# Macaron block with a routed feed-forward: expert rows written straight into per-expert DRAM regions with running ranks

## The edit

Each expert owns a fixed region of `slot_rows` in DRAM, 4096 + 128 rows long. Counts of picks run on from pair to pair, so a pair's places are known when its logits are. GpSimd scatters each normalised tile twice, once per pick, into the regions (64 indirect DMAs in each feed-forward), with the token number and the row's experts behind the 128 values (132 wide, 528 bytes). After the last pair only counts are left to be turned into a list of tiles; SyncE clears the rows behind each region's end, then loads each slot tile as one plain block. Results of both feed-forwards are scattered to row order, with targets that VectorE computes from what came with the rows; the attention stage loads them plainly. The one-hot table, `norm_rows`, the gathers and the index copies are gone. Each pair gains eight VectorE operations and eight small matmuls; the memsets called `carry_wait` go; most loops over pairs and GpSimd's over slot tiles are unrolled.

```diff
-            def route_rows(f):          # picks, ranks and the one-hot table for all pairs at once
...
+            def take_top(f, b):
+                wait_step(dve, prep[f]["logits_ready"], b)
+                for t in range(PAIR):
+                    tile = b.c * PAIR + t
+                    last = nc.vector.max(top_values[:, tile, :], logits[:, tile, :])
+                last.then_inc(prep[f]["top_ready"], 1)
+            def take_index(f, b):
...
+                    last = nc.vector.max_index(sent[:, tile, INDEX_AT:].bitcast(U32), top_values[:, tile, :],
+                                               logits[:, tile, :])
+            def mark_picks(f, b):       # counted[:, b, 1:, :] = column == index, one operation
+            def count_picks(f, b):      # counted[:, b + 1, 0, :] = sum of counted[:, b, :, :], one operation
+            def weigh_ranks(f, b):      # ranked = (ranks + shift) * picks, one operation
+            def take_places(f, b):      # place_i = sum over experts of ranked, one operation
...
+            def rank_picks(f, b):
+                wait_step(pe, prep[f]["picks_ready"], b)
...
+                for t in range(PAIR):
+                    out_tile = out_ps[:, t * TOP_K * EXPERTS:(t + 1) * TOP_K * EXPERTS]
+                    for k in range(TOP_K):
+                        nc.tensor.matmul(out_tile, before_bf[:, :], for_both(marked[:, t, k, :]),
+                                         start=k == 0, stop=False)
+                    for earlier in range(1 + t * TOP_K):
+                        last = nc.tensor.matmul(out_tile, ones_bf[:, :], for_both(counted[:, b.c, earlier, :]),
+                                                start=False, stop=earlier == t * TOP_K)
+                last.then_inc(prep[f]["ranks_ps"], 1)
...
-            def gather_step(j):         # index copy and gather
-            def gather_scatter_step(j): # index copy, gather of tile j, scatter of tile j - 7
-            def gather_back(b):         # 4 gathers a pair
+            def scatter_pair(f, b):
+                pool.wait_ge(prep[f]["place_ready"], b.c + 1)
+                pool.wait_ge(prep[f]["norm_ready"], b.c + 1)
                 for t in range(PAIR):
                     for k in range(TOP_K):
+                        tile = b.c * PAIR + t
+                        n = tile * TOP_K + k
                         nc.gpsimd.indirect_dma_start(
+                            out=slot_rows,
+                            out_offset=bass.IndirectOffsetOnAxis(ap=place_i[:, n:n + 1].bitcast(U32), axis=0),
+                            in_=sent[:, tile, 0:ROW_WIDTH], in_offset=None).then_inc(scattered[f], 16)
+            def scatter_result(f, j):
+                wait_step(pool, expert[f]["target_ready"], j)
+                wait_step(pool, expert[f]["result_ready"], j)
+                nc.gpsimd.indirect_dma_start(
+                    out=pick_rows,
+                    out_offset=bass.IndirectOffsetOnAxis(ap=target_i[:, j.slot(4):j.slot(4) + 1].bitcast(U32), axis=0),
+                    in_=result[:, j.slot(4), :], in_offset=None, bounds_check=TOP_K * ROWS - 1,
+                    oob_is_err=False).then_inc(result_stored[f][j.slot(4)], 16)
+            for f in range(2):
+                for b in range(PAIRS):
+                    scatter_pair(f, Step(b))
+                for j in range(SLOT_TILES):
+                    scatter_result(f, Step(j))
...
+            def load_tile(f, j):
+                at = row(j)
+                wait_step(sp, expert[f]["got_t_ps"], j.after(-4))
+                wait_step(sp, expert[f]["token_ready"], j.after(-4))
+                sp.dma_start(got[:, j.slot(4), :], slot_rows[bass.ds(at, TILE), :]).then_inc(gathered[f][j.slot(4)], 16)
+            def load_tiles(f):
+                rows.clear()
+                clear_ends(f)           # 8 stores of 128 zero rows, one behind each region's end
+                sp.wait_ge(route[f]["ends_cleared"], EXPERTS * 16)
+                sp.wait_ge(route[f]["rows_ready"], 1)
+                sp.wait_ge(scattered[f], PICKS * 16)
+                run_steps(sp, SLOT_TILES, 4, 0, 0, lambda j: load_tile(f, j), group=lambda first: load_rows(first, 4))
+                for s in range(4):
+                    sp.wait_ge(result_stored[f][s], len(range(s, SLOT_TILES, 4)) * 16)
...
+            def load_back(b):
+                wait_step(sp, comb[0]["added"], b.after(-4), PAIR)
+                sp.dma_start(back[:, b.slot(4), :, :, :].rearrange("p t k d -> p (t k d)"), back_rows(b.c, 1))\
+                  .then_inc(back_loaded[0][b.slot(4)], 16)
...
             def expert_step(f, s):
+                if s.after(1).within(SLOT_TILES):
+                    find_target(f, s.after(1))      # waits for tile s + 1 and for the scatter of tile s - 3
                 if s.within(SLOT_TILES):
                     add_bias2(f, s)
+                if s.after(1).within(SLOT_TILES):
+                    guard_target(f, s.after(1))
                 if s.after(3).within(SLOT_TILES):
                     copy_w1(f, s.after(3))
```

More of the change, by code:

```diff
@@ L45 @@
 WEIGHT_LOADS = 2 * EXPERTS + 7
[L47 to L52, removed]
+REGION = ROWS + TILE
+REGION_ROWS = EXPERTS * REGION
+REGION_SHIFT = EXPERTS // 2 * REGION
+TOKEN_AT = D
+INDEX_AT = D + 1
+NORM_STEP = D + 1 + EXPERTS
+ROW_WIDTH = D + 4
+NOWHERE = 1 << 30
 CONST_COLUMNS = {}
@@ L263, in build, with prep_bank, ps_logits, ps_ranks @@
         scores = psum("scores", QUADRANTS * BANK)
-        bank01, bank23 = scores[:, 0:2 * BANK], scores[:, 2 * BANK:4 * BANK]
-        bank4, bank5, bank6, bank7 = (psum(f"bank{i}", 512) for i in range(4, 8))
+        bank4, bank5, bank6, bank7 = (psum(f"bank{i}", BANK) for i in range(4, 8))
         scores_of = scores[:, :].rearrange("p (g c n) -> p g c n", g=QUADRANTS, c=PAIR)
-        ps_got_t = [bank01[:, 0:TILE], bank01[:, 512:512 + TILE]]
+        ps_got_t = [scores[:, 0:TILE], scores[:, BANK:BANK + TILE]]
         ps_hidden_t = [bank4, bank5]
-        ps_logits = [bank[:, 0:SEQ_LEN] for bank in (bank01, bank23, bank4, bank5)]
         ps_result = [bank6[:, 0:D], bank7[:, 0:D]]
+        ps_totals = scores[:, 0:EXPERTS]
+        def prep_bank(f, b):
+            if f:
+                return bank6[:, :]
+            return (scores[:, 0:BANK], scores[:, 2 * BANK:3 * BANK], bank4[:, :], bank5[:, :])[b.slot(4)]
+        def ps_logits(f, b):
+            return prep_bank(f, b)[:, 0:SEQ_LEN]
+        def ps_ranks(f, b):
+            return prep_bank(f, b)[:, EXPERTS * 2:EXPERTS * (2 + PAIR * TOP_K)]
         bias_router_loaded = sem("bias_router_loaded")
@@ L283, in build @@
[L283 to L287, removed]
+                     "logits_ps logits_ready top_ready index_ready picks_ready count_ready ranks_ps ranked_ready "
@@ L288, in build @@
+                     "place_ready", f"prep{f}") for f in range(2)]
+        scattered = [sem(f"scattered_{f}") for f in range(2)]
+        route = [sems("chain totals_ps ends_ready ends_cleared gap_ready exp_ready rows_ready experts_ready beyond_ready", f"route{f}")
+                 for f in range(2)]
+        expert = [sems("got_t_ps got_t_ready w1_copied hidden_t_ps hidden_t_ready result_ps "
+                       "result_ready token_ready target_ready", f"ffn{f}") for f in range(2)]
         gathered = [ring(f"gathered_ffn{f}", 4) for f in range(2)]
@@ L296, in build, with norm_tile @@
         out_stored = sem("out_stored")
         WEIGHTS_READY = [att["weights_ready0"], att["weights_ready1"]]
[L300 to L306, removed]
+        def norm_tile(s, b, t):
+            if s is att:
+                return norm[:, b.slot(2), t * D:(t + 1) * D]
+            return sent[:, b.c * PAIR + t, 0:D]
@@ L361, in _, with load_rows @@
                 sp.dma_start(w, source).then_inc(weights_loaded, 16)
-            run_steps(sp, SLOT_TILES, 4, 0, 0, lambda j: store_result(0, j))
-            run_steps(sp, PAIRS, 2, 0, 0, lambda b: store_norm(1, b, 1))
-            for s in range(4):
-                sp.wait_ge(result_stored[1][s], len(range(s, SLOT_TILES, 4)) * 16)
+            rows = {}
+            def load_rows(first, count):
+                _, values = nc.values_load_multi_w_load_instructions(
+                    first_row[0:1, bass.ds(first.n, count)], engines=[mybir.EngineType.SP], min_val=0,
+                    max_val=REGION_ROWS - TILE,
+                    skip_runtime_bounds_check_because="a tile's place in the packed order plus gaps between regions")
+                for i in range(count):
+                    rows[first.turn is None, first.c + i] = values[i]
@@ new lines, in row @@
+            def row(j):
+                key = (j.turn is None, j.c)
+                if key not in rows:
+                    load_rows(j, 1)
+                return rows[key]
+            def load_tile(f, j):
[3 more added lines that the diff above has]
```

(168 more changed lines are left out.)

438 lines of the change are left out of this document (147 added, 291 removed).

## The computation

```python
def _L0_ffn_ref(x, router_w, router_b, W1, b1, W2, b2):
    logits = jnp.einsum('bsd,de->bse', x, router_w) + router_b      # 8 experts
    topk_scores, topk_idx = jax.lax.top_k(logits, 2)
    topk_gates = jax.nn.softmax(topk_scores, axis=-1)
    ...
    def expert_step(acc, params):
        w1, bb1, w2, bb2, c = params                                # 128 -> 512 -> 128
        h = jax.nn.relu(jnp.einsum('bsd,df->bsf', x, w1) + bb1)
        y = jnp.einsum('bsf,fd->bsd', h, w2) + bb2
        return (acc + y * c[..., None], None)
...
x = x + 0.5 * _L0_ffn_ref(_layernorm(x), ...)
x = x + _L0_attn_ref(_layernorm(x), ...)
x = x + 0.5 * _L0_ffn_ref(_layernorm(x), ...)
```

## Baseline

| What | Value |
|---|---|
| median of 3 runs | 651.61 us (650.57 to 652.37) |
| the profiled execution's own time | 651.02 us |
| its span | 649.2 us |
| mean granted TensorE clock | 0.877 |
| PE busy | 450.4 us (69%) |
| DVE busy | 334.2 us (51%) |
| POOL busy | 328.9 us (51%) |
| ACT busy | 291.3 us (45%) |
| DMA packets, volume | 38745, 41.18 MB |

### Its profile

One profiled execution on the slowest core, in us unless ns is written; L12 is line 12 of the kernel. 1 busy time (PEld: TensorE's weight loads), 2 busy tenths in 40 slices (PEclk: granted clock), 3 DMA queues, 4 the chain that ended last, 5 costly groups with the idle time before them and its releaser, 6 DMA issues.

```text
span 649.2 us, 15255 instructions
## 1 busy us (share of the span) xinstructions
PE 450.4 (69%) x3891; PEld 390.0 (60%) x3892; DVE 334.2 (51%) x1258; ACT 291.3 (45%) x972; POOL 328.9 (51%) x464
## 2 busy tenths in 40 slices
PE   4714599999999267677668750449878878879730
PEld 3403599999999245455445540339777777768620
DVE  5799433333333148887877858953222223222238
ACT  5812266666666223434334331216545445545510
POOL 0013655555553477334420000467888888887840
PEclk9955699999999669998998995559999989998975
DMA  8820122222222112111110000001111111111147
GB/s 262 276 88 1 32 71 69 65 66 67 69 65 57 42 53 58 42 45 41 42 40 8 16 25 1 1 22 45 45 46 46 49 47 45 48 49 44 45 158 248
DMA packets 38745, 41.18 MB, mean 63 GB/s; under 512 B 7152, under 2 KB 31380, under 8 KB 38720
## 3 DMA queue, kind: packets, MB, share of 16 engines
q1 hardware_dynamic: 29424, 22.77, 11.1%
q0 software_dynamic: 8864, 17.72, 10.1%
q10 hardware_dynamic: 432, 0.41, 0.2%
HBM read 25.72 MB, written 15.60 MB: 64 GB/s over the span
## 4 chain that ended last, share of the span: by engine, by line
PE 28%; DVE 27%; issue 24%; POOL 6%; DMA 6%; ACT 5%; POOLq 2%; DVEq 1%; ACTq 0%; SPq 0%
PE bank L1051 12%; PE bank L1061 11%; DVE x_rows L871 5%; DVE hot L781 4%; DVE weights L885 3%; POOL pick_rows L421 3%; DMA got<-norm_rows,row_index 3%; DVE stats L637 2%; DMA pick_rows<-result,row_index 2%; POOL row_index L380 2%; DVE hot L775 2%; PE scores L1041 2%; ACT q_pair L577 2%; DVE moments L647 1%; ACT norm L511 1%
## 5 line engine op out<-in xcount | busy, mean ns | idle before, releaser
L559 ACT ACTIVATE hidden_t<-bank,w_now 128x128 f32<-128x128 f32 x568 | 162.4, 369 | 110.1 <-PE bank L1051 110.0
L1051 PE MATMUL bank<-got_t,w_now 128*128 128x128 f32 x1136 | 159.0, 284 | 11.0 <-ACT got_t L550 8.2
L386 POOL DMA_INDIRECT got<-norm_rows,row_index x142 | 139.6, 983 | 44.3 <-POOL row_index L380 30.0
L842 DVE TENSOR_TENSOR result<-bank,bias 128x128 f32<-128x128 f32 x142 | 41.4, 292 | 222.8 <-DMA pick_rows<-result,row_index 114.8
L1061 PE MATMUL bank<-w,hidden_t 128*128 x1136 | 152.5, 278 | 0.8 <-ACT hidden_t L559 0.8
L1051 PEld LDWEIGHTS bank<-got_t,w_now 128*128 128x128 f32 x1136 | 142.4, 197 | 17.8 <-ACT got_t L550 12.0
L1061 PEld LDWEIGHTS bank<-w,hidden_t 128*128 128x128 f32 x1136 | 140.5, 194 | 1.3 <-issue 1.2
L461 POOL TENSOR_TENSOR hot<-hot,column_bf 128x568 bf16<-128x568 bf16 x16 | 18.4, 1150 | 135.3 <-DVE hot L775 135.3
L421 POOL DMA_INDIRECT pick_rows<-result,row_index x71 | 74.9, 1055 | 20.8 <-issue 18.0
L444 POOL DMA_INDIRECT back<-slot_rows,back_index x64 | 61.0, 954 | 24.6 <-issue 18.7
L835 DVE COPY w_now<-w 128x516 f32 x142 | 62.7, 442 | 13.8 <-ACT hidden_t L559 9.7
(11 more groups left out here) (114 smaller groups left out, 497.6 us busy)
## 6 DMA issues: line engine op xcount, KB each, us to landing
slot_rows<-result SPq DMA_DIRECT2D x71, 64.0 KB, 1.5
w<-in_W SPq DMA_DIRECT2D x16, 256.0 KB, 3.9
w<-pick_rows SPq DMA_DIRECT2D x8, 512.0 KB, 7.6
got<-norm_rows,row_index POOLq DMA_INDIRECT x142, 2.6
norm_rows<-norm_first SPq DMA_DIRECT2D x16, 128.0 KB, 3.4
norm_rows<-norm SPq DMA_DIRECT2D x16, 128.0 KB, 1.7
out_rows<-x_rows SPq DMA_DIRECT2D x8, 256.0 KB, 3.8
pick_rows<-result,row_index POOLq DMA_INDIRECT x71, 2.3
```

Of the source, the lines that this page charges most:

```text
L386: nc.gpsimd.indirect_dma_start(out=got[:, j.slot(4), :], out_offset=None, in_=norm_rows, in_offset=bass.IndirectOffsetOnAxis(ap=row_index[ ...
L559: last = nc.scalar.activation(hidden_t[:, u, c * TILE:(c + 1) * TILE], ps_hidden_t[u][:, c * TILE:(c + 1) * TILE], ACT.Relu, bias=w1_now[: ...
L842: nc.vector.tensor_tensor(result[:, j.slot(4), :], ps_result[j.slot(2)], bias2[:, bass.ds(at, D)], ALU.add).then_inc(expert[f]["result_rea ...
L1051: last = nc.tensor.matmul(ps_hidden_t[u][:, c * TILE:(c + 1) * TILE], w1_now[:, u, c * TILE:(c + 1) * TILE], got_t[:, u, :], start=True, s ...
```

## Measured

Faster: a run takes 5.5% less time than it did.

The changed kernel takes 615.61 us (median of 4 runs, 615.44 to 615.88) against 651.88 us before (median of 4, 650.57 to 652.37). The ratio of the times is 0.9452, with a 95% interval of 0.9435 to 0.9468. It is 36 us faster; 602 us was forecast, in a range of 580 to 626.

The account below looks back on a forecast made before the run. TensorE was taken to bind the first run over slot tiles, GpSimd's queue the second, until the change. The sum 651.6 - 43 - 31 + 21 + 4 gave about 602 us, range 580 to 626.

Parts of the forecast that it names:

- The second run: Second run over slot tiles: with one scatter a tile left to GpSimd, falls to the first's pace, gaining 43 us.
- The first preparation: Before the first expert run: 64 scatters at GpSimd's 1.2 to 1.25 us each delay the start, losing 21 us.
- The second routing: After the last attention pair: 43.50 us shrinks to about 12 (places, four scatters, landing and first load), gaining 31 us.
- The attention stage: 16 pairs: eight VectorE operations add 1.2 us a pair, memsets and loop idle time go, scatters hide; net loss 4 us.
- Getting the results of the first feed-forward back: Return of results: costs about the same as before, no term in the sum.
- The strongest other way: Scatters in first and attention stages: 528-byte rows occupy GpSimd 2.5 us each; about 692 us; chance of slower 0.05.

## Review

### Why the forecast of 602 us was nearly right, and where it missed

The main cause of the 36 us is that GpSimd's queue no longer sets the pace of the second run over slot tiles. Before, each tile cost it a copy, a gather and a scatter, 2.67 us, over the 2.0 us that TensorE needs; now only the scatter is left, and the run takes 143.4 us instead of 190.0. With one gather a tile that nobody reads put back into that queue, and all else as changed, the run took 183.0 us again and the kernel 659.7 us.

- The second run was forecast to gain 43 us by falling to the first run's pace; it gained 46.6. The mechanism was right, and so was the size, but for the ends of the run, which the 185 us that the forecast started from leave out.
- The first preparation was forecast to lose 21 us, because 64 scatters leave GpSimd at 1.2 to 1.25 us each. It lost 27.6. The mechanism is shown: with a third scatter for each row tile, 32 more, the start of the first run moved by 40.45 us, 1.26 each. The size was short in both factors: the first scatter left at 15.25 us, not 13, and the spacing was 1.27 us on average, so that the last one ended at 96.2 us instead of 90 to 93.
- The second routing was forecast to shrink to about 12 us and so to gain 31, with four scatters left after the last pair. This is the step that failed. The stretch from the last logits to the second run, 42.0 us before, became 18.6: 2.0 us to the last places (3 forecast), 12.8 us for the ten scatters that were then still to be issued (four, 5 us, forecast), and 3.8 us for landing and the first load (4 forecast). In step s of the stage the scores of pair s + 1 are taken, the logits of pair s - 2 and the ranks of pair s - 3. So the places of the last four pairs come within 8 us when the stage drains, and their 16 scatters follow one another for 20 us. Another 2.2 us were lost between the last scores and the last logits; from the last scores to the second run the gain was 21.2 us in all. With the picking and ranking left out of this stage, so that scatters follow the normalised rows, that stretch shrank from 32.6 to 20.3 us. The forecast also took the second routing before as VectorE working alone: VectorE was busy for 38.4 of its 43.5 us, with 10.1 us of TensorE and 13.6 of GpSimd beside it. That changes nothing in the sum.
- The attention stage was forecast to lose 4 us net: 1.2 us a pair, 19 us, to eight small VectorE operations, less what the memsets and the loop's idle time would give back, some 15 us, for which it named no row. It lost 7.9. With the routing operations left out the pace went from 9.94 to 9.09 us a pair, so these operations, with their matmuls and waits, cost 13 us, less than forecast, and everything else gave back only 5 (9.41 us a pair before). That the net came within 4 us is luck: both terms were too large. Part of the cost has nothing to do with the durations of the operations. Between the first and last scores the granted clock fell to 0.50 nine times, against three times before and not once with the routing operations left out, each time for some three microseconds; in eight of the nine cases the score matmuls fell into them and took 1.84 to 2.09 us instead of 1.15. Three spare matmuls a pair in TensorE's gap held the clock at 1.00 and gave back 4.7 us of the stage and 3.9 us of the kernel. The forecast had no term for that. Why the longer list brings the clock down is not shown.
- Getting the results of the first feed-forward back was forecast at the same cost; the stretch from the end of the first run to the first scores shrank by 3.1 us; the cause of that is not shown. The tail is unchanged.
- The strongest other way was that 528-byte rows might cost GpSimd twice as much as 512. They do not: a scatter keeps it busy for 0.96 us, and it is 1.26 us from one to the next, where gathers of 512-byte rows before had 0.95 and 1.25.

The misses, 6.6 us in front, 9.8 in the second routing and 3.9 in the attention stage, against 3.6 us more won in the second run and 3.1 in getting the results back, make up the 13.6 us by which 602 was too low. That it was not further off is in part that these misses went both ways.

The Trainium skill, page "DMA: Bandwidth & Descriptors", section "SWDGE vs HWDGE vs iDMA", says that the descriptors of a DMA issued from GpSimd are computed by its cores in software, while those of SyncE or ScalarE are made by hardware, and that plain transfers belong to the latter. This case's trace fits that, though it compares an indirect transfer with a plain one: a scatter of 128 rows occupies GpSimd for 0.96 us, a plain block load of 66 KB occupies SyncE's queue for 0.33 us.

What stays open: the 7.0 us of the second run that the gather put back did not bring back; and the 0.32 us a pair by which the attention stage without routing work is quicker than before, which was not divided among the unrolled loops, the missing memsets, the plain loads and the clock.

### What to carry to other kernels

Count what an in-order queue has to issue for each step of a stage and compare it with that stage's binding engine: taking a gather out is worth the time down to where the next engine binds (2.67 to 2.0 us a tile, 47 us here), and a scatter put in costs its full 1.26 us where nothing else runs (64 of them 80 us here). Work moved into a pipelined stage trails by as many steps as the pipeline is deep, and what trails comes out at the end in one piece: here the places came four steps behind the scores, and the scatters of four pairs, 20 us, were left for the drain. After adding small operations to a stage, look at TensorE's granted clock as well as at busy times.

### What the runs showed of the hardware

An indirect DMA of 128 rows costs GpSimd nearly the same in every form used here, on average 0.95 and 0.98 us for the two gathers of 512-byte rows, 0.97 for scatters of 528-byte rows and 0.98 for scatters of 512-byte rows (1.06 in the kernel before), each with 0.30 us before the next where nothing is waited for. A plain block load of 66 KB landed 1.8 us after issue (median), an indirect gather of 64 KB 2.6.

TensorE's granted clock fell from 1.00 to 0.50 in eight of the nine periods of the attention stage from 309 to 402 us, with no idle time of TensorE over 1.5 us ahead of it, and came back some three microseconds later; in the ninth, of 9.77 us, it stayed at 1.00 though TensorE had been about as idle. What decides it there was not found; with three more matmuls of 128 x 256 in each pair the mean was 1.00 over 90 us of the stage. In the Trainium skill, page "TensorE: Matmul & The Clock Gate", section "Part 1: The HAM clock gate", the clock has just two levels, 1.2 and 2.4 GHz. The trace agrees: every recorded level is 0.50 or 1.00, and values between them stand only for stretches that hold a change. Spare matmuls shortened a stage in which VectorE is the busiest engine (107.4 us of the 130.7 from 271.34 to 402.00): it had waited 0.45 to 0.55 us in each of eight periods for scores that TensorE took at half clock.
